# Graph attention on one core: the mask matmuls' lead over the products, set apart for ScalarE's and VectorE's steps

## The diff under test

One lead of three steps for all masks becomes two leads: two steps for masks over ScalarE's scores, four for masks that VectorE reads. Because the loop goes by pairs with g even, an even step of ScalarE has its mask one iteration later than before and an odd one in the same iteration; for VectorE's steps, step 0 of a group keeps its iteration and step 3 has its mask one iteration earlier. Within an iteration VectorE's masks now come ahead of ScalarE's.

```diff
@@ -61,7 +61,8 @@
-    BANKS, LEAD, AHEAD = 5, 3, 4
+    BANKS, AHEAD = 5, 4
+    LEAD_A, LEAD_D = 2, 4
@@ -964,13 +965,20 @@
             TOTAL = NB * ST
-            for g in range(LEAD):
-                mask_step(g)
+            def masks(first, n):
+
+
+                for g in range(first + LEAD_D, first + LEAD_D + n):
+                    if 0 <= g < TOTAL and is_d(g):
+                        mask_step(g)
+                for g in range(first + LEAD_A, first + LEAD_A + n):
+                    if 0 <= g < TOTAL and not is_d(g):
+                        mask_step(g)
+
+            masks(-LEAD_D, LEAD_D)
             for g in range(0, TOTAL + LAG, 2):
 
-                for ahead in (g + LEAD, g + LEAD + 1):
-                    if ahead < TOTAL:
-                        mask_step(ahead)
+                masks(g, 2)
```

## The computation

```python
h = jnp.maximum(_layernorm(x, axis=-1), 0.0)
x_tan = _logmap0(h)                      # arctanh(norm) * h / norm, row by row
wh1 = x_tan @ a[:D]
wh2 = x_tan @ a[D:]
e = jax.nn.leaky_relu(wh1 + wh2.T, 0.2)
scores = jnp.where(adj > 0, e, -9e15)
attention = jax.nn.softmax(scores, axis=1)
out = x + _proj(_expmap0(attention @ x_tan))
```

## Baseline

| | |
|---|---|
| Median of 3 runs | 1261.22 us (1260.65 to 1261.8) |
| Profiled execution | 1260.74 us, its span 1258.9 us |
| TensorE matmul busy | 1195.1 us (95%) |
| TensorE weight load busy | 1173.9 us (93%) |
| VectorE busy | 1131.9 us (90%) |
| ScalarE busy | 1136.7 us (90%) |
| GpSimd busy | 337.0 us (27%) |
| Mean granted TensorE clock | 0.992 of full |

### One profiled run, no edit

How to read it: one execution, slowest core, us unless ns; L and a number is a source line. 1 busy time by engine, 2 the same in 40 slices (tenths; PEclk the granted TensorE clock), 3 DMA queues, 4 the chain that set the end, 5 groups by cost and what they waited for, 6 DMA issues and landing times.

```text
span 1258.9 us, 30657 instructions
## 1 busy us (share of the span) xinstructions
PE 1195.1 (95%) x11669; PEld 1173.9 (93%) x11669; DVE 1131.9 (90%) x1868; ACT 1136.7 (90%) x2012; POOL 337.0 (27%) x495
## 2 busy tenths in 40 slices
PE   6777999999999999999999999999999999999997
PEld 6667999999999999999999999999999999999996
DVE  7799999999999999998999999999999999999533
ACT  5896899998999999899899989899999999999995
POOL 3100104242241424133141424224142513314010
PEclk9997999999999999999999999999999999999998
DMA  9963887979979897998879987988988899887321
GB/s 231 184 138 58 145 156 146 165 156 167 173 130 172 152 168 147 163 174 144 165 140 172 155 155 157 167 163 139 170 156 162 147 167 176 148 162 140 49 35 34
DMA packets 198034, 186.55 MB, mean 148 GB/s; under 512 B 138432, under 2 KB 163072, under 8 KB 197888
## 3 DMA queue, kind: packets, MB, share of 16 engines
q0 software_dynamic: 44784, 138.17, 58.7%
q1 hardware_dynamic: 153104, 46.44, 21.6%
HBM read 281.02 MB, written 4.23 MB: 227 GB/s over the span
## 4 chain that ended last, share of the span: by engine, by line
PE 71%; ACT 8%; issue 7%; DMA 7%; DVE 6%; POOL 1%; SPq 0%; ACTq 0%; DVEq 0%; POOLq 0%
PE acc L959 60%; PE mb L944 11%; DMA s_sb<-in_adj_dram 5%; ACT mb L432 4%; ACT p_sb L445 2%; DVE junk L644 1%; DVE s_sb L546 1%; ACT s_sb L420 1%; DVE t_sb L717 1%; DVE sc L654 1%; DMA v<-in_x_dram 1%; DMA mt<-sc 1%; ACT sq L450 0%; DVE diag L701 0%; POOL s_sb L370 0%
## 5 line engine op out<-in xcount | busy, mean ns | idle before, releaser
L959 PE MATMUL acc<-v,p_sb 128*128 128x129 f32 x8192 | 1028.0, 279 | 0.0
L959 PEld LDWEIGHTS acc<-v,p_sb 128*128 128x128 f32 x8192 | 957.1, 192 | 0.0
L644 DVE CUSTOM_DVE_ANT_0 junk<-s_sb,brow 128x2048 bf16<-128x2048 bf16 x248 | 565.6, 2280 | 0.0
L445 ACT ACTIVATE p_sb<-mb,pbias 128x512 f32<-128x512 f32 x640 | 431.1, 677 | 18.3 <-PE acc L959 14.1
L432 ACT ACTIVATE mb<-a8row,rbias 128x512 f32<-128x512 f32 x640 | 435.0, 680 | 0.0
L445 ACT ACTIVATE p_sb<-t_sb,bias 128x512 f32<-128x512 f32 x384 | 276.2, 719 | 65.1 <-DVE t_sb L717 46.2
L370 POOL DMA_DIRECT2D s_sb<-in_adj_dram x256 | 165.5, 728 | 515.1 <-DMA mt<-sc 278.1
L944 PE MATMUL mb<-diag,s_sb 128*128 128x128 bf16 x3072 | 264.6, 220 | 30.5 <-ACT mb L432 20.3
L944 PEld LDWEIGHTS mb<-diag,s_sb 128*128 128x128 bf16 x3072 | 214.0, 98 | 47.5 <-ACT mb L432 30.8
L717 DVE SCALAR_TENSOR_TENSOR t_sb<-a8row,nb,mt 128x512 f32<-128x512 f32 x256 | 190.1, 744 | 1.2 <-ACT p_sb L445 1.2
L717 DVE SCALAR_TENSOR_TENSOR t_sb<-a8row,nb,mb 128x512 f32<-128x512 f32 x128 | 95.2, 744 | 78.8 <-PE mb L944 77.9
(11 more groups left out here) (121 smaller groups left out, 346.0 us busy)
## 6 DMA issues: line engine op xcount, KB each, us to landing
s_sb<-in_adj_dram POOLq DMA_DIRECT2D x256, 512.0 KB, 9.2
v<-in_x_dram SPq DMA_DIRECT2D x8, 512.0 KB, 7.2
a8row<-a_rows_dram SPq DMA_DIRECT2D x16, 256.0 KB, 3.6
ob<-in_x_dram POOLq DMA_DIRECT2D x15, 256.0 KB, 4.6
out_dram<-ob SPq DMA_DIRECT2D x15, 256.0 KB, 12.8
mt<-sc SPq DMA_TRANSPOSE x64, 4.9
xb<-in_x_dram SPq DMA_DIRECT2D x1, 256.0 KB, 4.8
out_dram<-ob SPq DMA_DIRECT2D x2, 128.0 KB, 1.8
```

What stands on the lines that cost most here:

```text
L445: nc.scalar.activation(p_sb[:, g % 4, :], source, ACT.Exp, bias=offset).then_inc(exp_ok, 1)
L644: V.tensor_tensor_reduce(product, mask_at(item // R, r), brow[:, k * QW:(k + 1) * QW], 1.0, -1.0, ALU.mult, ALU.max, pm[:, r, k:k + 1]).th ...
L959: last = T.matmul(acc[:, c:c + DV], p_sb[:, g % 4, r * P:(r + 1) * P], v[:, col_of(g), :], start=(j == 0 and r % 2 == 0), stop=True, skip_ ...
```

## Expected

TensorE was taken to bound the kernel, with 18.3 us of waits for scores that could go: about 9 us by the first gain, most of the rest by the second, 15 counted. 1261.2 - 15 = 1246 us, range 1240 to 1258.

## Measured

New time over old: 0.9945, so faster.

The changed kernel takes 1252.49 us (median of 7, 1247.25 to 1258.44) against 1260.65 us (median of 7) before: ratio 0.9945, interval 0.9925 to 0.9964. That is 8.2 us less, where 15 were forecast. Beside later runs it was timed twice more: 1249.69 us against 1258.48 (ratio 0.9938, 0.9917 to 0.9960) and 1254.62 us against 1261.82 (0.9955, 0.9936 to 0.9974). Its times spread over 7 to 11 us, those of the kernel before, timed beside it, over 6 to 9.

A forecast was written before the change was run, and what follows sets the result against it.

The forecast's parts named there:

- TensorE bounds, and only its waits can go: From 400 to 650 us TensorE is busy 244.7 of 250 us; only its 18.3 us of score waits can go.
- All waits lie at the end of a block: The 18.3 us in 33 waits for scores come only at block ends, 0.54 then 0.79 us at steps 17, 18.
- First gain: At the block's end step 19's mask replaces step 18's, its bank free about 0.6 us earlier: about 9 us in all.
- Second gain: Step 3's mask about 2.2 us earlier, so VectorE shortens ScalarE's 2.40 us gap at block ends, taking most of the rest.
- The way to the other side: Masks wait for exponentials in every 16-step group, ScalarE loses its lead: 0.2 us in 64 groups, about 1265 us; chance 0.08.

## Review

### Why the prediction was right in direction and wrong in size

The forecast was 1246 us, 15 us less than before; measured are 1252.5 us, 8.2 us less (1249.7 and 1254.6 us on two other occasions, 0.6% and 0.45% less). The time lies within the range of 1240 to 1258 us, but the gain is about half of what was forecast.

**TensorE bounds, and only its waits can go: right, but the waits were counted too low.** Its weight loads take the same time in both kernels (1173.9 us). The forecast counted the 18.3 us that matmuls waited for scores; the weight loads, which overlap them, waited 27.8 us for scores between 150 and 1220 us. In the trace of an execution of 1249.5 us (its span 11.2 us shorter) the matmuls' waits of all kinds fell from 18.8 to 11.6 us and the weight loads' from 28.4 to 18.9; another 2.5 us went before the first block's end.

**All waits lie at the end of a block: wrong.** Of the matmuls' 18.8 us of waits, all but 0.5 for scores, only 12.4 us did. 6.4 us, 14 times 0.45 us, lay some 15 us earlier, where ScalarE is held back by four scaled sums and TensorE waited for a score although its product was ready. This part is what the change took away. It is taken away twice over: with ScalarE's masks asked for later, TensorE no longer needs that score so soon; with VectorE's masks earlier, VectorE is in time for the scaled sums, and the score comes sooner. ScalarE's masks at a lead of two alone took 1249.1 us, VectorE's at a lead of four alone 1245.8 us, and the two together 1252.5 on another occasion.

**First gain, 0.5 to 0.6 us per block because TensorE, at the block's end, waits for an exponential and no longer for a later score: the exchange came, the gain did not.** The waits for scores there are gone, and 13.4 us of waits for exponentials stand in their place in the first trace (9.5 and 9.1 us in two later ones). The exponential did end some 0.6 us before the score that was waited for earlier (315.14 against 315.72 us at one block's end). But at that block's end TensorE's waits stayed the same, 0.36 + 0.96 us after 0.54 + 0.79 before, the 0.36 us now being for the matrices that scale the masks (diag).

**Second gain, VectorE comes earlier to the block's end and so shortens the time for which ScalarE waits for its score tile there: this is the step that failed.** ScalarE's wait there grew from 2.40 to 2.82 us at the block looked at, and all its waits for VectorE's tiles from 33.3 us to 46.8, 39.1 and 39.0 in three traces. VectorE did get ahead: its waits for masks fell from 67.8 to 23.8 us, and in the block looked at it was at the end 3.8 us earlier. But a piece of work that it has ahead of diag (the matrices that scale the masks), the pass that makes the newest part of adj 0/1, waits for a load, and these waits rose from 10.8 us to 49.5, 40.3 and 40.9 us in three traces. The load is issued only when ScalarE's last scaled sum is done, and lets the pass start some 12 us after that sum; a lead that doesn't bring the sum forward is of no use there. The main cause of the small gain is this: VectorE's lead was turned into a wait for the load, and TensorE's matmuls waited at 13 block ends 18.5, 11.4 and 12.0 us, about as long as the 12.4 of before or longer. With the pass moved behind the work that ScalarE waits for, they had no wait at all there, and the changed kernel took 1239.0 us. The same move without the change took 1251.5 us, so the leads are worth 12.5 us once the load is out of the way. That this is near the 15 forecast is luck: with the pass moved, neither kernel has a wait at the block ends, where the forecast had its gain, and the weight loads' waits elsewhere fell from 18.0 to 10.7 us.

The load alone isn't the whole of it. VectorE's lead without ScalarE's gained 15.7 us although the pass stood where it was and VectorE waited 30.3 us for the load; the waits at the block ends were 5.9 us. There diag came 12.9 us after the sum, and in the whole change 14.1, 13.5 and 13.5 us.

**The way to the other side, ScalarE losing its lead and TensorE waiting for exponentials in every group of 16 steps: not seen.** Outside the block ends TensorE's matmuls waited 1.4, 0.2 and 0.7 us in three traces, from 150 to 1220 us. But there is a loss of another kind: both leads together are slower than VectorE's alone, by their ratios to the kernel before (0.9938 to 0.9955 against 0.9887). It goes with where another such pass of VectorE's stands, one over rows of adj that landed long before. In the whole change it starts 0.76 us into GpSimd's issue of the addition of x at 8, 8 and 7 of 13 block ends; there the issue takes 2.20 us and not 1.31, and the pass that waits for the load comes 0.8 to 1.4 us later. With that other pass moved the changed kernel took 1246.2 us, against 1254.6 us beside it. The time shows that its place matters. That the held-up issue does it isn't shown: the load's own issue starts later at those ends in only one of the three traces (2.4 us after the sum against 2.0), and with the pass moved TensorE's waits at the block ends fell only from 12.0 to 9.1 us in the traces. Issuing the load ahead of the addition instead took all waits from the block ends and gave 1256.6 us, because the store and the next transposes came late.

### What to carry to other kernels

- An engine that is let off one wait runs on to its next one. Before a lead is counted as gain, follow the engine's own order to the next thing that it waits for, and ask what sets that: here a load released by another engine, of which the kernel before already showed 10.8 us in 12 waits.
- List all waits of the bounding engine with their times before saying where they lie. Those of the same kind in two places can have two causes, and two changes that remove the same one don't add: 12.4 and 15.7 us alone, about 8 together.
- Work that waits for a transfer belongs behind the work that other engines wait for; moving one pass was worth 10 us by itself and at least 13 with the leads, which gained 8 by themselves.
- Look at the weight loads' waits as well as at the matmuls'. Two traces whose matmuls waited 8.7 and 8.2 us had spans 11.7 us apart; their weight loads had waited 18.0 and 10.7 us.

### What the runs showed of the hardware

GpSimd's DMA issue (256 KB, 1.31 us by itself) takes 2.20 us when VectorE's 128x4096 bf16 pass (1.22 us) starts 0.76 us into it, and ends 0.2 us after the pass (23 of 39 block ends in three traces). It can go the other way round: with VectorE's lead alone the pass started 0.4 us before the issue was done and took 1.43 us, and the issue kept its 1.31 us; at one block end of that trace it was again the issue that was long, 2.36 us. The Trainium skill, page "SBUF — State Buffer", section "Who interferes with whom", has VectorE's two-port modes and GpSimd take turns on a shared pair of ports, an exclusive lock under which the second comer blocks. The traces agree that one of the two is held up in both cases; which mode the pass runs in no row names. Where by that section the first comer keeps the ports for its whole instruction, here the issue, taken as one instruction, had begun first and was still held up, so on this point the measurement decides.

The changed kernel also reaches the full clock sooner at the start. From 105 to 115 us (TensorE's matmul and weight load, VectorE, ScalarE, GpSimd busy us; granted clock, DMA share, GB/s), before and then changed:

```profile
105.00:115.00 10.00, 10.00 (x83) 9.96 (x84) 10.00 (x12) 7.93 (x13) 0.00 (x0) 0.82 0.22 42
```

```profile
105.00:115.00 10.00, 9.53 (x92) 9.30 (x91) 10.00 (x15) 7.90 (x14) 0.00 (x0) 0.98 0.15 29
```

From 95 to 105 us both stood at about 0.50 (1.2 GHz), after some 8.5 to 9 us in which TensorE waited for diag. At 0.98 the engine got through 92 records where it did 83. In the two later traces of the changed kernel the clock of this stretch was 0.99 and 0.89. The rows don't show that it brought the first block's end forward by its 2.5 us: from the start of the first transposed exponential to that of the 17th both kernels take 18.64 us (101.88 to 120.52 us before, 101.23 to 119.87 changed). What brought the clock up sooner was not tried.
